# Softmax attention: scores against all 32 keys of a block, the other sequence's keys left out on VectorE

### Which function is being tuned?

```python
def _mha(x, Wqkv, bqkv, Wo, bo):
    S, B, _ = x.shape                     # S = 16, B = 256
    qkv = x @ Wqkv.T + bqkv
    q, k, v = jnp.split(qkv, 3, axis=-1)
    to_heads = lambda t: t.reshape(S, B, H, hd).transpose(1, 2, 0, 3)
    q, k, v = (to_heads(q), to_heads(k), to_heads(v))
    scores = jnp.einsum('bhqd,bhkd->bhqk', q, k) * (1.0 / np.sqrt(hd))
    att = jax.nn.softmax(scores, axis=-1)
    o = jnp.einsum('bhqk,bhkd->bhqd', att, v)
    o = o.transpose(2, 0, 1, 3).reshape(S, B, D)
    return o @ Wo.T + bo
```

### Which lines change?

The queries are kept in one plain copy `q_s` (one ScalarE operation instead of two). Each 32 rows of queries are multiplied with all 32 keys of their block in one product of 128 columns, in place of two accumulated ones of 64, so SB holds 256 columns. VectorE picks each row's own 16 scores: one operation multiplies the first half of the keys by mask 0 into `s16`, a second multiplies the other half by mask 1 and adds. The maximum and the subtraction then read `s16`, and both stand after these two operations in the body. SB is released by the second operation and not by the subtraction. The clearing of `q_x`, and the waits for it, are gone.

```diff
@@ -234,7 +234,7 @@
         hid, = parts(hid_f, (2, FC, 2 * P))
 
         k_x, p_t = parts(early, (3, HM, 2 * P), (3, 4, 2 * HM, 32))
-        _, q_x, p_c, s16, v_m = parts(late, (2 * P,), (3, 2, 2 * P), (3, 2 * P), (3, 2 * HM, 16), (6, 2, P))
+        _, q_s, p_c, s16, v_m = parts(late, (2 * P,), (3, 2 * P), (3, 2 * P), (3, 2 * HM, 16), (6, 2, P))
         zt_m, zg_t = zt[:, :, :, :].rearrange("p c n t -> p (c n) t"), z0[:, :, :, :].rearrange("p c n t -> p c (n t)")
 
         we_t, passed, rows_m, rows_c, ends_m = parts(late, (3, EW), (ET, 1 + E), (ET, E), (ET, E), (E, E))
@@ -825,7 +825,7 @@
         assert len(G_PARTS) == len(X_PARTS)
         m_s = {k: sem("m_" + k) for k in (
             "stats0", "stats1", "agg0", "agg1", "step", "rstd", "shift", "z0", "z1", "turned0", "turned1", "zt0", "zt1",
-            "qv", "kk", "q", "k", "kd", "v", "s", "max", "centred", "exp", "sum", "prob", "p_c", "att", "att_t", "wo",
+            "qv", "kk", "q", "k", "kd", "v", "s", "own", "max", "centred", "exp", "sum", "prob", "p_c", "att", "att_t", "wo",
             "wo_kept", "gate", "gate_read", "best", "seen", "gone0", "hot", "rank", "placed", "pos", "pay_x")}
         p_in = [sem(f"m_p_in{k}") for k in range(3)]
         sorted_ = [sem(f"m_sorted{k}") for k in range(PAYS)]
@@ -836,7 +836,6 @@
 
         def clear_p(dve, hats):
 
-            nc.vector.memset(q_x[:, :, :, :], 0.0).then_inc(p_cleared, 1)
             dve.wait_ge(hat_kept, hats)
             nc.vector.memset(p_t[:, :, :, :], 0.0).then_inc(p_cleared, 1)
 
@@ -868,7 +867,7 @@
                 def body(i, s, has, lap):
                     c = i % 3
                     if i == 0:
-                        sp.wait_ge(p_cleared, 2 * n + 2)
+                        sp.wait_ge(p_cleared, n + 1)
                     sp.wait_ge(g["p_c"], o + i + 1)
                     after(sp, g["att"], o + i - 2)
                     for q in range(4):
@@ -929,15 +928,12 @@
                         pe.wait_ge(g["q"], o + p + 1)
                         pe.wait_ge(g["k"], o + p + 1)
                         pe.wait_ge(g["kd"], o + p + 1)
-                        after(pe, g["centred"], o + p)
+                        after(pe, g["own"], 2 * (o + p))
                         for t in range(2):
-                            for two in range(2):
-                                for q in range(4):
-                                    at = t * P + 32 * q
-                                    last = nc.tensor.matmul(SB[32 * q:32 * q + 32, t * 64:(t + 1) * 64],
-                                                            q_x[:, c, two, at:at + 32],
-                                                            k_x[:, c, :, at + 16 * two:at + 16 * two + 16],
-                                                            start=(two == 0), stop=(two == 1))
+                            for q in range(4):
+                                at = t * P + 32 * q
+                                last = nc.tensor.matmul(SB[32 * q:32 * q + 32, t * P:(t + 1) * P], q_s[:, c, at:at + 32],
+                                                        k_x[:, c, :, at:at + 32], start=True, stop=True)
                         last.then_inc(g["s"], 1)
                     if has(0):
                         pe.wait_ge(g["zt0"], o + i + 1)
@@ -991,16 +987,9 @@
                         nc.scalar.activation(s16[:, p % 3, :, :], s16[:, p % 3, :, :], ACT.Exp).then_inc(g["exp"], 1)
                     if has(2):
                         p, c = i - 2, (i - 2) % 3
-                        if p == 0:
-                            act.wait_ge(p_cleared, 2 * n + 1)
                         act.wait_ge(g["qv"], o + p + 1)
                         after(act, g["s"], o + p - 2)
-                        for two in range(2):
-                            mine = slice(16 * two, 16 * two + 16)
-                            last = nc.scalar.activation(q_x[:, c, two, :].rearrange("p (n k) -> p n k", k=32)[:, :, mine],
-                                                        QV[:, 0:256].rearrange("p (n k) -> p n k", k=32)[:, :, mine],
-                                                        ACT.Copy, scale=DM ** -0.5)
-                        last.then_inc(g["q"], 1)
+                        nc.scalar.activation(q_s[:, c, :], QV[:, 0:256], ACT.Copy, scale=DM ** -0.5).then_inc(g["q"], 1)
                     if has(1):
                         p = i - 1
                         act.wait_ge(g["turned0"], o + p + 1)
@@ -1056,7 +1045,7 @@
                 g = m_s
 
                 def body(i, s, has, lap):
-                    scores = SB[:, 0:2 * HM * 16].rearrange("p (g k) -> p g k", k=16)
+                    scores = SB[:, 0:2 * HM * 32].rearrange("p (g two k) -> p g two k", two=2, k=16)
                     logits = GB[:, 0:2 * E].rearrange("p (t e) -> p t e", t=2)
                     weight = rank_w[:, :].unsqueeze(1).to_broadcast([P, 2, E])
                     if has(13):
@@ -1082,7 +1071,7 @@
                     if has(7):
                         p = i - 7
                         dve.wait_ge(g["s"], o + p + 1)
-                        nc.vector.tensor_reduce(out=mx[:, p % 3, :], in_=scores, axis=AX.X, op=ALU.max).then_inc(g["max"], 1)
+                        nc.vector.tensor_scalar_mul(s16[:, p % 3, :, :], scores[:, :, 0, :], pmask[:, 0:1]).then_inc(g["own"], 1)
                     if has(8):
                         p, c = i - 8, (i - 8) % 3
                         dve.wait_ge(g["sum"], 3 * (o + p) + 3)
@@ -1090,6 +1079,11 @@
                                                 s16[:, c, :, :].unsqueeze(2).to_broadcast([P, 2 * HM, 2, 16]),
                                                 inv2[:, c, :, :].unsqueeze(3).to_broadcast([P, 2 * HM, 2, 16]),
                                                 ALU.mult).then_inc(g["prob"], 1)
+                    if has(7):
+                        p, c = i - 7, (i - 7) % 3
+                        dve.wait_ge(g["own"], 2 * (o + p) + 1)
+                        nc.vector.scalar_tensor_tensor(out=s16[:, c, :, :], in0=scores[:, :, 1, :], scalar=pmask[:, 1:2],
+                                                       in1=s16[:, c, :, :], op0=ALU.mult, op1=ALU.add).then_inc(g["own"], 1)
                     if has(11):
                         p, c = i - 11, (i - 11) % 3
                         dve.wait_ge(g["stats1"], o + p + 1)
@@ -1099,8 +1093,10 @@
                         last.then_inc(g["agg1"], 1)
                     if has(7):
                         p, c = i - 7, (i - 7) % 3
+                        dve.wait_ge(g["own"], 2 * (o + p) + 2)
+                        nc.vector.tensor_reduce(out=mx[:, c, :], in_=s16[:, c, :, :], axis=AX.X, op=ALU.max).then_inc(g["max"], 1)
                         dve.wait_ge(g["max"], o + p + 1)
-                        nc.vector.tensor_tensor(s16[:, c, :, :], scores, mx[:, c, :].unsqueeze(2).to_broadcast([P, 2 * HM, 16]),
+                        nc.vector.tensor_tensor(s16[:, c, :, :], s16[:, c, :, :], mx[:, c, :].unsqueeze(2).to_broadcast([P, 2 * HM, 16]),
                                                 ALU.subtract).then_inc(g["centred"], 1)
                     if has(8):
                         p, c = i - 8, (i - 8) % 3
```

### Where does the old version spend its time?

How to read it: one execution, slowest core, us unless ns; L and a number is a source line. 1 busy time by engine, 2 the same in 40 slices (tenths; PEclk the granted TensorE clock), 3 DMA queues, 4 the chain that set the end, 5 groups by cost and what they waited for, 6 DMA issues and landing times.

```text
span 746.9 us, 19831 instructions
## 1 busy us (share of the span) xinstructions
PE 649.4 (87%) x5918; PEld 558.9 (75%) x5918; DVE 508.6 (68%) x1987; ACT 324.6 (43%) x861; POOL 435.9 (58%) x951
## 2 busy tenths in 40 slices
PE   4799999986899994799997899999599985699993
PEld 2678888873588873699996677887378874598993
DVE  2568888855789865588885344343689865587884
ACT  2233322311588851455551221221498852355551
POOL 5545555664448886177775433441448887076776
PEclk9799999998799975799999999999799986699997
DMA  7940000004012242223324000000412221232220
GB/s 197 339 160 15 22 14 14 14 22 127 11 33 83 81 157 71 73 82 83 90 54 122 20 22 15 22 21 22 121 37 74 83 83 66 70 85 79 79 72 21
DMA packets 58745, 53.35 MB, mean 71 GB/s; under 512 B 7632, under 2 KB 53628, under 8 KB 58480
## 3 DMA queue, kind: packets, MB, share of 16 engines
q1 hardware_dynamic: 51338, 36.65, 18.2%
q0 software_dynamic: 5568, 12.97, 4.8%
q10 hardware_dynamic: 1766, 2.83, 1.1%
HBM read 31.07 MB, written 19.83 MB: 68 GB/s over the span
## 4 chain that ended last, share of the span: by engine, by line
PE 44%; DVE 23%; POOL 13%; issue 9%; DMA 3%; DVEq 3%; ACT 2%; ACTq 1%; POOLq 1%; SPq 0%
PE wide L1515 4%; PE bank L1501 4%; PE wide L1488 4%; DVE early L753 3%; POOL sorted_dram L1220 3%; PE bank L1353 3%; DVE hid_f L1405 3%; PE bank L946 2%; DVEq L1398 2%; PE bank L937 2%; PE wide L462 2%; PE bank L890 2%; POOL rstd L540 2%; DVE stats L1401 2%; DVE z L544 2%
## 5 line engine op out<-in xcount | busy, mean ns | idle before, releaser
L1353 PE MATMUL bank<-zt,late 128*128 128x128 f32 x624 | 93.3, 291 | 3.5 <-DVE hid_f L1405 1.6
L1310 POOL TENSOR_TENSOR rstd<-var_e,half_neg 128x1 f32<-128x1 f32 x78 | 55.4, 710 | 69.7 <-DVE var_e L1415 65.9
L1353 PEld LDWEIGHTS bank<-zt,late 128*128 128x128 f32 x624 | 79.8, 197 | 12.0 <-issue 4.4
L1220 POOL DMA_INDIRECT sorted_dram<-rows_e,pos x64 | 66.1, 1032 | 20.2 <-issue 15.2
L526 POOL TENSOR_TENSOR both_m<-stats 128x2 f32<-128x2 f32 (+1 forms) x54 | 10.8, 200 | 102.4 <-DVE stats L517 102.3
L1386 ACT ACTIVATE late<-we 128x512 f32 x78 | 49.3, 632 | 30.6 <-PE bank L1353 23.3
L1364 PE MATMUL wide<-late,hid_f 128*128 128x128 f32 x416 | 55.2, 276 | 0.8 <-DVE tmp L1411 0.8
L1364 PEld LDWEIGHTS wide<-late,hid_f 128*128 128x128 f32 x416 | 50.6, 192 | 1.2 <-issue 1.1
L1405 DVE TENSOR_SCALAR hid_f<-bank 128x256 f32<-128x256 f32 x78 | 33.1, 425 | 21.3 <-PE bank L1353 14.6
L1201 POOL TENSOR_TENSOR var_m<-mvs,eps 128x2 f32<-128x2 f32 (+1 forms) x50 | 10.3, 206 | 64.0 <-DVE mvs L1154 31.8
L540 POOL TENSOR_TENSOR rstd<-spread_m,half_neg 128x2 f32<-128x2 f32 (+1 forms) x54 | 45.0, 834 | 4.2
(11 more groups left out here) (267 smaller groups left out, 1935.1 us busy)
## 6 DMA issues: line engine op xcount, KB each, us to landing
rows_e<-sorted_dram SPq DMA_DIRECT2D x78, 128.5 KB
xa<-x_dram SPq DMA_DIRECT2D x9, 640.0 KB, 6.4
we<-L_ffn_W SPq DMA_DIRECT2D x16, 256.0 KB
x_dram<-xout SPq DMA_DIRECT2D x32, 128.0 KB, 1.8
early<-late SPq DMA_DIRECT2D x128, 32.0 KB
sorted_dram<-L_attn_a_x ACTq DMA_DIRECT2D x2, 1028.0 KB
rows_e<-L_ffn_b SPq DMA_DIRECT2D x1, 2048.0 KB
sorted_dram<-rows_e,pos POOLq DMA_INDIRECT x64, 2.9
```

What stands on the lines that cost most here:

```text
L1220: nc.gpsimd.indirect_dma_start(sorted_dram[n][:, :], bass.IndirectOffsetOnAxis(ap=pos[:, p % 3, t:t + 1], axis=0), pay[:, p % PAYS, t, :], ...
L1310: nc.gpsimd.tensor_tensor(rstd[:, s % 3, 0:1], var_e[:, s % 3, :], half_neg[:, 0:1], ALU.pow).then_inc(g["rstd"], 1)
L1353: last = nc.tensor.matmul(to[:, (m % 2) * P:(m % 2 + 1) * P], we_t[:, c1, m * P:(m + 1) * P], zt[:, c1, 0, 0:P], start=True, stop=True)
```

### What were the times without the change?

| what | value |
|---|---|
| median of 3 runs | 746.65 us (746.33 to 749.63) |
| the profiled execution: its time, its span | 748.86 us, 746.9 us |
| busy: TensorE, weight loads, VectorE, ScalarE, GpSimd | 649.4, 558.9, 508.6, 324.6, 435.9 us |
| mean granted TensorE clock | 0.928 of full |
| first attention, pipeline with its tail | about 180 to 300 us |
| second attention, pipeline with its tail | about 523 to 640 us |
| second attention, 560.20 to 565.30 (one body): VectorE busy | 5.00 of 5.10 us |
| 565.30 to 570.40: VectorE busy | 4.91 of 5.10 us |
| 570.40 to 575.50: VectorE busy | 4.76 of 5.10 us |
| 575.50 to 580.50: VectorE busy | 4.49 of 5.00 us |
| second attention, reload of x: first part issued, time to landing | 524.58 us, 2.1 us |

### What was predicted before the run?

TensorE's gapless chain of waits, 5.1 us a full body, was taken as the bound, VectorE close behind. Terms -0.3 - 1.9 - 0.9 + 1.2 + 0.6 = -1.3 us gave 745.4 us, with 742.8 to 749.6 us 8 times in 10.

### What happened to the run time?

Change in run time: +0.28%.

The changed kernel takes 750.50 us (median of 42 executions, 747.42 to 753.65); the kernel before, also in 42 executions, 748.26 us. The ratio is 1.0028, 95% interval 1.0018 to 1.0039: slower by 2.1 us (1.3 to 2.9). The 746.65 us that stood for the kernel before until now was the median of 3 executions, so the forecast is best held against the difference: 1.3 us less was forecast.

A forecast was written before the change was run, and what follows sets the result against it.

The forecast's parts named there:

- Half the products are worth nothing to speak of: TensorE, full bodies: 16 new score products take 0.64 us a body against 0.66; 0.3 us gained over all 32 bodies.
- The small clearing (of the queries' buffer) is on the path, 1.9 us and 0.9 us: Attention starts: it delays the next clearing by 1.93 us; removal gains 1.9 us, then 0.9 us because x's reload lands late.
- The picking adds 0.5 us to a body: VectorE: two added operations, some 0.2 us each back to back, and subtraction right behind its maximum: about 0.5 us a body.
- Early bodies pay in the second attention only, 1.2 us: Slack before score products is 0.3 us: 0.4 us for each of three bodies; the first attention's weight products hide it.
- In the full bodies VectorE falls behind and the lag is absorbed, 0.3 us for each attention: VectorE falls about 1 us behind over four bodies; results needed 1 to 2 us later, later bodies lighter; 0.3 us per attention.
- Scattering bounds the tail, unchanged: Tail of the attentions: scattering sets its length, so the change adds nothing there.
- The way to the other side: VectorE's lag reaches TensorE, 0.5 us in some seven bodies of both attentions: 5 to 7 us more, about 751 us.

### Why was the prediction wrong?

About 745.4 us was forecast, 1.3 us less than before; measured were 750.50 us, 2.1 us (1.3 to 2.9) more than before. (Of the 5.1 us between the two times 1.6 lie in the median of the kernel before, 746.65 us in 3 executions and 748.26 us in 42.) The main cause is VectorE's added work: with the two picking operations (and the maximum moved behind them) taken out of the changed kernel it took 743.84 us, 3.6 us under before, so that they cost 5.7 us, by some 2 either way, where 1.8 us had been charged for them. Two such operations added to the kernel before, with nothing else of the change, cost it 4.1 us. A step below is the time from the score products of one pair to those of the next.

- **Half the products are worth nothing to speak of.** Forecast 0.3 us. Right: a full body took 5.07 to 5.08 us with the new products and no picking, 5.08 to 5.09 us before. Eight products of 128 columns took 0.64 us a body, sixteen accumulated ones of 64 columns 0.65 to 0.66 us.
- **The small clearing (of the queries' buffer) is on the path, 1.9 us and 0.9 us.** The mechanism was right. In the first attention the gap from VectorE's statistics to the large clearing (of the probabilities' buffer) shrank from 2.2 to 0.6 us, so 1.6 us and not 1.9 went there. Putting it back into the changed kernel lengthened the two attentions by 2.8 us in the traces and the whole by 4.5 us, with about 2 us of uncertainty.
- **The picking adds 0.5 us to a body.** Somewhat too little: from the first operation on the scores to the transposition it went from 0.85 to 1.49 us, 0.64 us. The two operations, of 0.33 and 0.34 us, start 0.25 and 0.26 us ahead of what follows them, not 0.2, and the maximum starts 0.28 us ahead of the subtraction that waits for it, and waits itself for the second of the two.
- **Early bodies pay in the second attention only, 1.2 us.** This step failed for the first attention, where the prediction had weight products hide the cost. The rival reading was there to be had: the products of weights that fill its early bodies on TensorE are copied out by VectorE, two operations of 0.7 us in a body. With the picking the chain of waits there (from 198 to 209 us) runs through VectorE alone, where it ran along TensorE with a piece of ScalarE before, and the step from pair 3 to pair 4 went from 4.14 to 5.08 us:

```profile
203.72 0.70 DVE we L481
...
204.51 0.69 DVE we L481
205.20 0.08 DVE inv L1059
205.28 0.26 DVE late L1074
205.55 0.33 DVE p_x L1078
205.88 0.27 DVE late L1085
```

  Against the changed kernel without picking, the steps to pairs 2 to 5 cost 1.3 us in the first attention and 1.6 us in the second: 2.9 us where 1.2 us had been charged.
- **In the full bodies VectorE falls behind and the lag is absorbed, 0.3 us for each attention.** This step failed outright. The steps to pairs 6 to 15 cost 1.2 us in the first attention and 1.6 us in the second, 2.8 us where 0.6 us had been charged. VectorE's waits were 0.1 to 0.5 us in a body of 5.1 us, and 0.64 us were added; a body of VectorE without any wait then lasts 5.28 us, and TensorE's is drawn to the same length: in each full body looked at it waits some 0.36 us for ScalarE, and ScalarE for GpSimd, which works on VectorE's statistics. That this is no carry-over from the early bodies was tested: with the extra operations in pairs 4 on alone, early bodies stayed as before and the full ones of pairs 9 to 12 still took 5.13 to 5.30 us; with them in pairs 0 to 3 alone, these stayed at 5.08 or 5.09 us. The prediction took the distance from a result to its next use as slack that can be used up over several bodies; little of it was there to use.
  A part of it is work that the prediction didn't count: the subtraction now reads SBUF instead of PSUM, beside it GpSimd's first small operation takes 0.32 us instead of 0.20, and the 0.12 us come back to VectorE as a longer body (5.28 us, where the same two operations with a subtraction out of PSUM gave 5.16).
- **Scattering bounds the tail, unchanged.** From the last score products to the last scatter it was 30.28 and 30.25 us before, 30.79 and 30.57 us in the changed kernel and 30.24 and 30.26 us without the picking. A term of about 0.8 us had been put at nothing.
- **The way to the other side** that was named, the lag passing through the roots and ScalarE to TensorE in some seven bodies of both attentions, is what the traces show, by the very waits told above, at 0.1 to 0.3 us in most of these bodies (0.5 at most) rather than 0.5; with the early bodies of the first attention it made the difference. That its 751 us lie near the measured 750.50 is in part luck: it was reckoned from 746.65 us as the time of the kernel before and meant some 4.4 us more than before, where 2.1 were measured.

By the terms: the rest of the change -3.6 us (forecast -3.1), picking +5.7 us (forecast +1.8). The gain was sized nearly right; the failure is in where VectorE had room.

A rival cause, that the two operations cost by their place ahead of the exponential, is out as the main one: the kernel before with the same two at the end of the body took 1.0063 of before's time, with them in place 1.0055. How the cost spreads over the bodies does depend on the place.

### What carries over to other kernels?

Where two engines take nearly the same time for a body of a pipeline (here 5.1 us, with 0.1 to 0.5 us of waits on the second), work moved from one to the other must be compared with the second one's waits in each body; don't count on a lag being absorbed over bodies. Measure an added operation by the distance between starts, its wait for the one before included. Look at early bodies, where the pipeline fills, on their own: the engine that other stages' leftovers use there may not be the one that the full bodies suggest. And look at what runs beside the new operations on GpSimd: here the source of one subtraction, SBUF or PSUM, was worth 0.12 us a body.

### What did the runs show of the hardware?

- **Source in PSUM or in SBUF.** The product with a mask, 128 columns in f32, took 330 ns at least and 335 ns in the middle out of PSUM, and 229 and 268 ns out of SBUF, in the kernel with the two operations at the end. The Trainium skill, "VectorE: DVE Perf Modes", section "Why PSUM operands drop a tier", says that PSUM has one read port for VectorE and that a PSUM operand in fp32 holds it to the plain rate; the trace agrees in direction. In SBUF the same operation took 470 to 650 ns in 8 of 32 cases, and each time it ended 0.02 to 0.09 us behind an operation of GpSimd; out of PSUM it never took over 351 ns.
- **VectorE and GpSimd side by side on SBUF.** VectorE's product on `seen` (16 columns, all in SBUF) took 170 ns at its shortest. In the full bodies of all eight profiled kernels, wherever it took 250 ns or more (up to 750), it ended 0.02 to 0.04 us behind GpSimd's operation on `rows_e`. The other way about, GpSimd's operation on 4 columns took 0.32 us beside a VectorE subtraction with both sources in SBUF and 0.20 us beside one out of PSUM. The pairing in time is shown; why it is so isn't.
- **TensorE's clock at an attention's start.** In both kernels the granted clock fell to half (1.2 GHz) at each start, where TensorE waits for the reload. Windows of the kernel before (first fence) and of the changed one (second). Behind the length of the stretch stand the busy times of TensorE, weight loads, VectorE, ScalarE and GpSimd, and then the granted clock:

```profile
190.00:192.00 2.00, 1.73 (x34) 1.47 (x35) 0.96 (x5) 1.53 (x6) 1.80 (x5) 0.50 0.00 0
...
194.00:196.00 2.00, 2.00 (x5) 0.98 (x4) 1.37 (x7) 0.00 (x0) 0.00 (x0) 0.60 0.00 0
```

```profile
190.00:192.00 2.00, 2.00 (x17) 1.21 (x10) 1.36 (x5) 1.62 (x6) 1.77 (x7) 0.98 0.00 0
...
194.00:196.00 2.00, 1.88 (x20) 1.24 (x21) 1.87 (x6) 1.93 (x7) 0.40 (x3) 1.00 0.00 0
```

  Half clock lasted to about 195.6 us in the one and to 190 us in the other, and the step to pair 1 took 6.97 and 4.58 us. In all six profiled kernels with the clearing this step took 5.92 to 6.97 us, in the two without it 4.34 and 4.58 us. That the clearing's end lets TensorE resume sooner and so brings the full clock back sooner fits this, and would be part of what the clearing cost; one profile of each kernel doesn't prove it, and the second attention doesn't repeat it (3.82 us without, 3.10 to 3.62 us with it). Nor is the pattern the same each time: with the clearing put back into the changed kernel the granted clock was 0.97 in 186 to 188 us, half in 190 to 192 and 0.77 in 192 to 194. The Trainium skill, "TensorE: Matmul & The Clock Gate", section "What's actually happening", has it that "the default state is throttled, and activity releases the throttle"; the rows agree as far as they go: in both kernels the full clock came back while products ran.
